# First attention: who normalises the probabilities of the second tile

## The diff under test

The stage `sums0` leaves POOL's order and body. In VectorE's, each tile's multiply stands right behind its own sum and reciprocal, instead of tile 0's behind the sums of both. The reciprocal is now followed by an ordering step (`link`), since the next instruction reads it. TensorE waits for one semaphore per tile, both set by VectorE.

```diff
@@ ORDER, "first" and "loop"
-        "gpsimd": ("xn sums0_0 sums0_1 key_blocks1"),
+        "gpsimd": ("xn key_blocks1"),
...
-        "gpsimd": ("stats1- stats4- key_blocks3- xn sums0_0 sums0_1 norm4- key_blocks1 stats3 norm3"),
+        "gpsimd": ("stats1- stats4- key_blocks3- xn norm4- key_blocks1 stats3 norm3"),
@@ POOL
-                def normalise(g):
-                    pool.wait_ge(rsum_ready, (turn * G + g) * TILES + 2)
-                    pool.tensor_tensor(out=prob[:, g, 1, :].rearrange("p (h k) -> p h k", k=KL),
-                                       in0=prob[:, g, 1, :].rearrange("p (h k) -> p h k", k=KL),
-                                       in1=rsum["0"][:, g, 1, :].unsqueeze(2).broadcast_to([P, HEADS, KL]),
-                                       op=ALU.mult).then_inc(norm_pool, 1)
@@ VectorE, sums0
                         link(dve.reduce_sum(sums[:, g, t, :], pv, axis=AX.X))
-                        dve.reciprocal(rsum["0"][:, g, t, :], sums[:, g, t, :]).then_inc(rsum_ready, 1)
-                    dve.tensor_tensor(out=prob[:, g, 0, :].rearrange("p (h k) -> p h k", k=KL),
-                                      in0=prob[:, g, 0, :].rearrange("p (h k) -> p h k", k=KL),
-                                      in1=rsum["0"][:, g, 0, :].unsqueeze(2).broadcast_to([P, HEADS, KL]),
-                                      op=ALU.mult).then_inc(norm_vec, 1)
+                        link(dve.reciprocal(rsum["0"][:, g, t, :], sums[:, g, t, :]))
+                        dve.tensor_tensor(out=pv, in0=pv, in1=rsum["0"][:, g, t, :].unsqueeze(2).broadcast_to([P, HEADS, KL]),
+                                          op=ALU.mult).then_inc(norm_of_tile[t], 1)
@@ TensorE, p0T
-                        if t == 0:
-                            pe.wait_ge(norm_vec, turn * G + g + 1)
-                        else:
-                            pe.wait_ge(norm_pool, turn * G + g + 1)
+                        pe.wait_ge(norm_of_tile[t], turn * G + g + 1)
```

More of the change, by code:

```diff
@@ L356, in build @@
         exps_ready = sem("exps_ready")
-        rsum_ready = sem("rsum_ready")
-        norm_vec, norm_pool = sem("norm_vec"), sem("norm_pool")
+        norm_of_tile = [sem("norm_of_tile%d" % t) for t in TS]
         prob2_ready = sem("prob2_ready")
@@ L527, in stages @@
                 return {"xn": input_norm, "key_blocks3": lambda: key_blocks("3", turn), "key_blocks1": lambda: key_blocks("1", turn),
-                        **of_each("sums0", normalise),
                         "stats1": lambda: power("1", turn + 1, 0, G - 1), "stats3": lambda: power("3", turn + 1, 0, G - 1), "stats4": lambda: power("4", turn + 1, 0, G - 1),
```

## What the kernel has to compute

```python
def _L0_xattn_ref(hidden_states, key_value_states, wq, wk, wv, wo, norm_w):
    var = jnp.mean(jnp.square(hidden_states), axis=-1, keepdims=True)
    normed = hidden_states * jax.lax.rsqrt(var + EPS) * norm_w
    ...
    q, k, v = split_heads(normed @ wq), split_heads(kv @ wk), split_heads(kv @ wv)
    scores = jnp.einsum('bhqd,bhkd->bhqk', q, k)
    attn = jax.nn.softmax(scores.astype(jnp.float32), axis=-1)
    ctx = jnp.einsum('bhqk,bhkd->bhqd', attn, v)
    ...
    return hidden_states + ctx @ wo

x = _L0_xattn_ref(x, ctx_1024, wq, wk, wv, wo, norm_w)   # layer 0, "first attention"
x = _L1_xattn_ref(...)                                  # attention 1, feed-forward
x = _L2_xattn_ref(...)                                  # attention 2, one head
x = _L3_xattn_ref(...)                                  # attention 3, feed-forward
```

## Baseline

| | |
|---|---|
| time, median of 3 runs | 627.93 us (625.96 to 630.17) |
| profiled execution, its own time | 627.52 us |
| its span in the profile | 625.7 us |
| TensorE (PE) busy | 575.8 us, 92% |
| VectorE (DVE) busy | 429.2 us, 69% |
| ScalarE (ACT) busy | 375.1 us, 60% |
| POOL busy | 147.0 us, 23% |
| chain that ended last | PE 77%, DVE 11%, ACT 7%, issue 4%, POOL 2% |
| L499, POOL's multiply of tile 1 | x16, 44.0 us, 2752 ns each |
| L839, VectorE's multiply of tile 0 | x16, 18.6 us, 1161 ns each |

### Its profile

One profiled execution on the slowest core, in us unless ns is written; L12 is line 12 of the kernel. 1 busy time (PEld: TensorE's weight loads), 2 busy tenths in 40 slices (PEclk: granted clock), 3 DMA queues, 4 the chain that ended last, 5 costly groups with the idle time before them and its releaser, 6 DMA issues.

```text
span 625.7 us, 12794 instructions
## 1 busy us (share of the span) xinstructions
PE 575.8 (92%) x4994; PEld 447.0 (71%) x4994; DVE 429.2 (69%) x988; ACT 375.1 (60%) x713; POOL 147.0 (23%) x162
## 2 busy tenths in 40 slices
PE   4978899999999999999999999999999999998755
PEld 4756676769686877769686877769686877767535
DVE  2595479577975689577975689477975689474533
ACT  2552477457864687557854787557854777557143
POOL 4030102203031322313131322313131323212013
PEclk9989899999999999999999999999999999999798
DMA  7400000000001000100001000100001000000001
GB/s 227 90 0 2 1 2 1 27 2 1 1 3 43 1 1 2 43 2 2 0 2 43 1 2 1 43 2 2 1 2 43 2 1 2 18 2 1 0 1 35
DMA packets 18347, 10.21 MB, mean 16 GB/s; under 512 B 3440, under 2 KB 17648, under 8 KB 18288
## 3 DMA queue, kind: packets, MB, share of 16 engines
q1 hardware_dynamic: 18288, 9.39, 5.7%
HBM read 7.28 MB, written 2.10 MB: 15 GB/s over the span
## 4 chain that ended last, share of the span: by engine, by line
PE 77%; DVE 11%; ACT 7%; issue 4%; POOL 2%; POOLq 0%; DVEq 0%
PE ps_big L1205 10%; PE ps_small L1237 5%; PE ps_big L1268 5%; PE ps_big L1228 5%; PE ps_big L1286 5%; PE ps_big L1172 4%; PE ps_big L1237 4%; PE ps_big L1189 4%; PE ps_big L1348 4%; DVE nmax L802 4%; ACT probT L602 3%; PE ps_big L1301 3%; PE ps_big L1340 3%; DVE early L817 2%; PE ps_small L1061 2%
## 5 line engine op out<-in xcount | busy, mean ns | idle before, releaser
L802 DVE TENSOR_REDUCE nmax<-ps_big 128x16 f32<-128x1024 f32 x96 | 114.2, 1217 | 57.5 <-PE ps_big L1268 53.3
L602 ACT ACTIVATE probT<-ps_big 128x1024 f32<-128x1024 f32 x64 | 62.0, 1021 | 53.1 <-PE ps_big L1290 53.1
L507 POOL TENSOR_TENSOR rstd<-var,half_power 128x4 f32<-128x4 f32 (+1 forms) x26 | 25.1, 966 | 242.2 <-DVE var L862 242.2
L499 POOL TENSOR_TENSOR early<-early,rsum 128x1024 f32<-128x1024 f32 x16 | 44.0, 2752 | 144.7 <-DVE rsum L838 144.7
L613 ACT ACTIVATE hT<-ps_big,cols 128x256 f32<-128x256 f32 x128 | 49.9, 476 | 14.3 <-PE ps_big L1205 14.1
L557 ACT ACTIVATE probT<-ps_big 128x1024 f32<-128x1024 f32 x32 | 31.9, 1020 | 43.4 <-PE ps_big L1228 43.0
L630 ACT ACTIVATE pre<-pre,shift,rstd 128x128 f32<-128x128 f32 x92 | 37.8, 483 | 11.3 <-POOL shift L508 11.3
L1205 PE MATMUL ps_big<-y_hi,up_hi 128*128 128x256 f32 x128 | 39.2, 307 | 0.8 <-DVE y_lo L897 0.8
L817 DVE TENSOR_TENSOR early<-ps_big,nmax 128x1024 f32<-128x1024 f32 x32 | 39.2, 1224 | 1.1
L587 ACT ACTIVATE early<-early,rs 128x1024 f32<-128x1024 f32 x32 | 36.5, 1149 | 4.4 <-DVE early L817 4.2
L837 DVE TENSOR_REDUCE sums<-early 128x16 f32<-128x1024 f32 x32 | 37.9, 1186 | 0.0
(11 more groups left out here) (268 smaller groups left out, 1361.9 us busy)
## 6 DMA issues: line engine op xcount, KB each, us to landing
x_in<-x SPq DMA_DIRECT2D x8, 256.0 KB, 3.5
out<-pre SPq DMA_DIRECT2D x7, 256.0 KB, 2.5
early<-L_xattn_wk SPq DMA_DIRECT2D x1, 512.0 KB, 3.7
early<-L_xattn_wq SPq DMA_DIRECT2D x1, 512.0 KB, 4.5
early<-L_xattn_wv SPq DMA_DIRECT2D x1, 512.0 KB, 6.5
early<-L_xattn_wo SPq DMA_DIRECT2D x1, 512.0 KB, 7.8
c_in<-ctx SPq DMA_DIRECT2D x8, 64.0 KB, 2.3
m_in<-mask_Bx1x1xS_if SPq DMA_DIRECT2D x8, 64.0 KB, 3.4
```

Source lines behind the costliest of these rows:

```text
L499: pool.tensor_tensor(out=prob[:, g, 1, :].rearrange("p (h k) -> p h k", k=KL), in0=prob[:, g, 1, :].rearrange("p (h k) -> p h k", k=KL), i ...
L602: act.activation(probT[l][:, g, 4 * half:4 * half + 4, :], psum[b.region][:, :].rearrange("p (c q) -> p c q", q=QL), ACT.Exp, scale=scale) ...
L802: return dve.tensor_reduce(out=nmax[l][:, g, part * HEADS:(part + 1) * HEADS], in_=ps[:, :].rearrange("p (h k) -> p h k", k=KL), op=ALU.ma ...
```

## A guess before measuring

TensorE was taken to bound the steady part, with VectorE as full around the change. Stalls of 1.2 us per pass, 8.4 us in seven, less 0.5 us in the first pass, on 627.9 gave near 636 us, range 629 to 641.

## On the chip

New time over old: 1.0226, so slower.

The kernel takes 641.08 us (median of 4 runs, 640.64 to 645.4) against 627.89 us before (now the median of 4): the ratio is 1.0226, 95% interval 1.0194 to 1.0258, so it is slower by about 13 us. The profiled execution took 640.64 us, with a span of 638.9 us (before: 625.7).

A forecast was written before the change was run, and what follows sets the result against it.

The forecast's parts named there:

- the time that the change adds to VectorE per sequence: In VectorE's `sums0` work: a second multiply of 1.16 us plus about 0.1 us for the ordered reciprocal, 1.25 us per sequence.
- the first pass: TensorE's loads there waited for the multiply of tile 0, which now comes earlier, worth about 0.5 us back.
- two stalls: TensorE stalls 0.7 us for xT of sequence 1 and 0.5 us at sequence 1's transposes, 1.2 us per pass.
- probabilities which come earlier: Tile 0 about 1.2 us earlier, tile 1 near 314.1 against 314.53 us; gains nothing, as TensorE waited for neither in steady passes.
- VectorE's idle time in this stretch: From the maxima of the first scores to those of attention 3: a gap of 0.22 us and two as small.

## Afterwards

### Why the direction was right and the size too small

The prediction was 636 us, range 629 to 641; measured were 641.08 us, a loss of 13.2 us against the 8.1 forecast. The mechanism held in the steady passes; two terms of the sum failed, the time that the change adds to VectorE per sequence (1.25 us forecast, 1.50 measured) and the first pass (0.5 us back forecast, 1.5 us lost).

**The main cause.** The change holds VectorE 1.50 us longer per sequence (from the first sum of the stage to the next stage 5.36 us instead of 3.86; this is called the hold), in a stretch of the pass where VectorE has almost no idle time, and its in-order queue hands that on to two results that TensorE needs right afterwards: xT for the scores of attention 2, and the maxima of attention 3, which empty the PSUM regions for the next transposes. TensorE, which sets the pace, then stands idle 0.74 us and 0.77 us in each of seven passes; counted from start to start the two stalls delay it by 0.82 and 0.84 us. The pass grew from 70.1 to 71.8 us. That this is VectorE time, and neither the absence of POOL nor the order of the tiles by itself, is shown: with an extra VectorE sum and POOL's multiply kept, the pass grew by 1.17 us and the kernel's time by 1.5% (ratio 1.0149); with the new order alone, tile 1 left to POOL, it did not grow (628.17 against 627.83 us).

**What held.** The prediction said that probabilities which come earlier gain nothing in the steady passes, as TensorE waited for neither tile there: the list of waits names no multiply of them, before or after. It placed two stalls, at the scores of attention 2 and at the transposes of sequence 1, and they came there, once per pass each. With the change made for sequence 0 alone only the first came, for sequence 1 alone only the second, and their passes grew by 0.82 and 0.87 us, near the 1.71 of the whole. And it took VectorE's idle time in this stretch as 0.22 us and two gaps as small; the two are 0.40 and 0.31 us:

```profile
314.95 0.29 DVE L919 TENSOR_REDUCE nmax<-ps_big 128x2 f32<-128x128 f32 x1 [0.40 <-PE ps_big L1360]
...
316.01 0.17 DVE L925 RECIPROCAL rsum<-sums 128x2 f32<-128x2 f32 x1 [0.31 <-ACT prob L622]
```

They lie behind xT, and the first is a wait for TensorE. After the change that one is gone, so that VectorE made up part of its delay while TensorE stood. The prediction's sum allowed for this, since behind the first stall it moved VectorE by the stall and not by the hold.

**What failed, first: the hold.** The sum took 1.25 us per sequence, one multiply of 1.16 and about 0.1 for ordering, the latter from no row. It was 1.50, the stage 5.36 us long instead of 3.86. With both multiplies on VectorE but in the old order the stage was 4.99 us, so the second multiply is 1.13 us and the interleaving 0.37, not 0.1. The price of a dependent start is read from two starts: a multiply that follows the reciprocal of the other tile started 0.17 us after it (319.03 to 319.20), and one that has to wait for its own reciprocal 0.29 us after it (314.60 to 314.89). Two such starts make 0.24 us of the 0.37. The rest is in the durations: the second sum and the multiplies took 1.16 us where they followed a reciprocal with no wait, and 1.21 to 1.23 us in the new order (the sums' mean went from 1186 to 1212 ns, the multiply's from 1161 to 1225); why was not tried. The Trainium skill, in "VectorE: DVE Perf Modes", section "The DRAIN you can't avoid", reports a chain of copies as equally long with and without semaphores between them; the starts above, of a multiply behind a small reciprocal, differ by 0.12 us, and here the measurement decides.

That is what made the stalls too small. They were sized 0.7 and 0.5 us, 1.2 per pass; they delayed TensorE by 0.82 and 0.84, and the pass grew by 1.71. The prediction's own steps, fed with a hold of 1.50 us, give 0.95 and 0.75, 1.7 per pass: the sum would have been right, its split between the two not. The transposes took 2.20 us instead of 1.97, as their second tile waited for the second half of the maxima, which the forecast did not follow, but only 0.05 us of that is left two bursts on. Over seven passes of 1.7 us that makes 11.9 us instead of 8.4.

**Second, and with the wrong sign: the first pass.** It was to give back 0.5 us, since TensorE's weight loads there seemed to wait for the multiply of tile 0. They waited for a PSUM region: that multiply had ended at 37.86 us, the subtraction that empties the region ended at 40.24, and TensorE started at 40.39. In the first pass VectorE's order has the sums of sequence 0 ahead of the last scores of layer 0 (`sums0_0 s0_11`), and TensorE's transposes need the region that those scores occupy: the wait is on the subtraction, 2.8 us before and 4.3 us after. It was 2.8 us too with the change made for sequence 1 alone, and 4.3 us with it made for sequence 0 alone. So the first pass costs 1.5 us.

These two terms give 11.9 + 1.5 = 13.4 us, against 13.2 measured in the medians. The interval of the ratio alone is 2 us to either side, so that they meet within 0.2 us is in part luck. With only the hold put right the forecast would have been 627.9 + 11.9 - 0.5 = 639.3 us; the first pass is the other 2 us.

**The spans need one more term.** In the two profiled executions the ledger is different in its parts. Up to attention 1's cast into `nmaxT` in the first pass (63.3 us before) the kernel after lies 0.3 us behind: it started the first sums 1.5 us earlier (32.41 against 33.92 us), and lost 1.8 us from there to the cast. The early start is not the change's: over the eight profiled executions of this document it lies between 32.26 us (one more sum) and 34.13 us (the change for sequence 1 alone). From that cast to the same one in the last loop pass, seven passes on, it loses 11.0 us, the first of them only 0.8 as TensorE's granted clock was 0.91 before and 0.96 after between 60 and 100 us. Behind that it loses 1.9 us, in the last pass, which has no first attention and, from 555.5 and 566.8 us on, nearly the same list of waits. Stretches of it before, and then after (us, busy times, the granted clock third from the right, DMA):

```profile
575.50:585.50 10.00, 7.72 (x46) 5.76 (x48) 2.85 (x10) 5.86 (x19) 1.55 (x4) 1.00 0.00 0
585.50:595.80 10.30, 8.09 (x72) 5.22 (x72) 5.69 (x9) 1.00 (x2) 0.00 (x0) 0.52 0.00 0
595.80:625.70 29.90, 16.43 (x148) 13.61 (x148) 11.04 (x43) 11.96 (x26) 8.97 (x14) 0.90 0.07 19
```

```profile
586.80:596.80 10.00, 8.04 (x42) 6.15 (x41) 2.37 (x9) 5.91 (x19) 1.61 (x4) 0.88 0.00 0
596.80:608.10 11.30, 8.90 (x76) 5.63 (x72) 6.20 (x10) 1.01 (x2) 0.00 (x0) 0.50 0.00 0
608.10:638.90 30.80, 17.45 (x148) 14.84 (x148) 11.05 (x43) 12.08 (x26) 9.02 (x14) 0.83 0.06 18
```

In the last stretch of each, TensorE has the same 148 matmuls in 1.0 us more busy time, at 0.83 instead of 0.90: more of it at the lower of its two levels (1.2 and 2.4 GHz). That the tail with its clock varies without this change is seen in the others: from attention 3's last cast into `nmaxT` to the end it took 29.9 us with the change for sequence 1 alone and 31.9 us with the extra sum. Why the clock fell earlier in one than in another wasn't tried.

**One account for all runs.** The growth of a pass is what VectorE is held longer in both sequences less 1.3 us. The kernels tried are the change, parts of it, and the kernel before with one VectorE instruction added per sequence, a sum or a second multiply (the latter held VectorE 2.84 us, since it met POOL's multiply, and took 666.98 us):

| | both holds, us | pass, us more | difference |
|---|---|---|---|
| the change | 3.00 | 1.71 | 1.29 |
| both tiles on VectorE, old order | 2.26 | 0.96 | 1.30 |
| one more sum | 2.50 | 1.17 | 1.33 |
| one more multiply, the two passes at full clock | 5.68 | 4.4 | 1.3 |
| the change for sequence 0 alone | 1.50 | 0.82 | 0.68 |
| the change for sequence 1 alone | 1.50 | 0.87 | 0.63 |
| new order alone | 0.46 | 0.00 | all absorbed |

The difference is the slack ahead of the two stalls, about 0.65 us each. The 1.3 us was read from the other rows; the row of one more sum was then forecast with it, at 1.2 us, before it ran.

### What to carry to other kernels

An engine that is busy 69% of the time on average may have no idle time in the stage where work is added: read its timeline there, and follow the queue behind the added instruction to the first two or three results that the pacing engine takes. Handing over earlier is worth nothing where nobody waited, and the price is paid by what stands behind. Size such a move by the start-to-start distance of the whole stage, not by the duration of the instruction added; subtract the slack once for each place where the pacing engine meets the queue. Take delays from start to start as well: idle time ahead of a row, or a group that got longer, need not be what is left of them a few bursts on.

### What the runs showed of the hardware

- POOL's multiply and VectorE's multiply of 128x1024 elements, all inputs in SBUF, took turns. POOL's took 2.75 us when VectorE's had started 0.16 us ahead of it and 1.90 us with none beside it. A VectorE multiply that started inside POOL's took 2.92 us instead of 1.16. In the kernel before, only POOL was slower (all 16 multiplies: mean 2752 ns, VectorE's 1161 ns), and off the path: with POOL's multiply alone and at 1.90 us, in the new order, the kernel took 628.17 us against 627.83. POOL's durations in a profile are rough, VectorE's 2.92 us is not. By the Trainium skill, "SBUF — State Buffer", section "Who interferes with whom", a VectorE instruction with two SBUF inputs and a GpSimd instruction that reads SBUF exclude each other for the whole instruction, and the one that starts first keeps the other out; the trace agrees, in both orders.
- A VectorE sum with a single input ran at its usual 1.22 us inside POOL's 2.75 us multiply, and the VectorE maxima out of PSUM at 2.35 us for two beside it. The same section says that on trn2 a reduction never contends with GpSimd, and the trace agrees.
- TensorE's granted clock dipped in some passes of the kernel with the extra multiply on VectorE, where TensorE stood 2.1 us ahead of the scores of attention 2: the mean was 0.95 in four of six passes and 1.00 in the other two, worth 0.7 to 0.8 us in a pass. With the change, whose stalls are up to 0.8 us, six passes had one length within 0.05 us. That the long stall brought the dip was not tried by itself.
